# Second attention of a two-block transformer: zero-padded operands, scores of 512 columns, work ordered bank by bank

## The edit

The buffers of keys and values hold one batch instead of a pair, in two slots. The values get a slot of 256 columns for each head of a group, with zeros in the rows of the other heads, so that one product over all 128 rows gives the scores of two heads for 128 score rows: 512 columns, one bank. There are four such units in a group. All steps (scores, maxima, subtraction, exponentials) go unit by unit, with TensorE three units ahead; the context of a group is formed in both halves in one go. The zeros are written once to DRAM from a cleared buffer, and ten transfers of 512 KB clear the two buffers while the first block's experts run. The loads of keys and values are 24 for each of the eight batches; some of VectorE's and TensorE's work for the projections is moved from the end of the first block's experts into the groups. One of the buffers of exponentials moves.

```diff
+UPG = 4
+NU = NG * UPG
+LEAD = 3
...
-        EX = sb("EX", [128, 3, HPG, 2 * S])
-        VS = sb("VS", [128, 2, GPP, S], fp32r)
-        KS = sb("KS", [128, 2, GPP, S], fp32r)
+        EX = sb("EX", [128, 2, HPG, 2 * S])
+        VS = sb("VS", [128, 2, GPB, HPG, S], fp32r)
+        KS = sb("KS", [128, 2, GPB, S], fp32r)
...
+            sp.wait_ge(s["wt_clear"], 1)
+            sp.dma_start(scratch["zero"], WT[:, :, :].rearrange("p r n -> p (r n)")).then_inc(s["zeros_out"], 16)
...
-            def kv_load(p, heads=range(HPG)):
-
-                for r in range(KVR):
-                    sp.wait_ge(kv_out[r], 16 * TPP * (p + 1) // KVR)
-                if p >= 2:
-
-                    sp.wait_ge(s["s1_ps"], HPG * GPP * (p - 1))
+            def kv_load(b, heads=range(HPG)):
+
+                for t in (TPB * b, TPB * b + 1):
+                    sp.wait_ge(kv_out[t % KVR], 16 * (t // KVR + 1))
+                if b < 2:
+                    sp.wait_ge(s["kv_clear"], 16 * N_CLEAR)
+                else:
+
+                    sp.wait_ge(s["s1_ps"], UPG * GPB * (b - 1))
                 for j in heads:
-                    for dst, parts in ((VS, (0, 1, 0)), (KS, (2, 2, 3))):
+                    for dst, parts in ((VS[:, b % 2, :, j, :], (0, 1, 0)), (KS[:, b % 2, :, :], (2, 2, 3))):
                         for n, o in enumerate(parts):
-                            src = scratch["kv"][o, cols(p), :].rearrange(
+                            src = scratch["kv"][o, b * S:(b + 1) * S, :].rearrange(
                                 "(g j d h) c -> j d g (h c)", j=HPG, d=DH, h=2)[j]
-                            sp.dma_start(dst[32 * j + DH * n:32 * j + DH * n + DH, p % 2, :, :].bitcast(fp32), src
-                                         ).then_inc(kv_in[p], 16)
+                            sp.dma_start(dst[32 * j + DH * n:32 * j + DH * n + DH].bitcast(fp32), src
+                                         ).then_inc(kv_in[b], 16)
+
+            def kv_clear(n):
+
+                if n == 0:
+                    sp.wait_ge(s["c0_read"], B)
+                    sp.wait_ge(s["zeros_out"], 16)
+                if n < 2 * GPB:
+                    dst = VS[:, n // GPB, n % GPB, :, :].rearrange("p j s -> p (j s)")
+                else:
+                    dst = KS[:, n - 2 * GPB, :, :].rearrange("p g s -> p (g s)")
+                sp.dma_start(dst.bitcast(fp32), scratch["zero"]).then_inc(s["kv_clear"], 16)
...
                     gate_load(p * E + e)
+                    if p == 0:
+                        kv_clear(e - GR)
+                    if p == 1 and e < GR + 2:
+                        kv_clear(e + GR)
                     if p >= 2 and e == GR + 1:
                         kv_store(p - 2, 0)
                     if p == NP - 1 and e > GR + 1:
-                        kv_load(0, [2 * (e - GR - 2), 2 * (e - GR - 2) + 1])
+                        kv_load(e - GR - 2)
                 if p + 1 < NP:
                     gates_store(p + 1)
                     for e in range(GR):
                         gate_load((p + 1) * E + e)
+                        if p == 0:
+                            kv_clear(e + GR)
                         if p == 2 and e == 1:
                             kv_store(0, 1)
             kv_store(1, 1)
-            kv_load(1)
+            load_experts_1(0)
             kv_store(2)
-            load_experts_1(0)
+            kv_load(2)
             attention_out(0)
-            kv_load(2)
+            kv_load(3)
             attention_out(1)
             load_experts_1(1)
+            kv_load(4)
             attention_out(2)
             kv_store(3)
-            kv_load(3)
+            kv_load(5)
             attention_out(3)
             load_experts_1(2)
+            kv_load(6)
             attention_out(B - 4)
+            kv_load(7)
             attention_out(B - 3)
             gates_store(NP)
...
+                dve.wait_ge(s["zeros_out"], 16)
...
-                if p == NP - 1 and i == 17:
-                    kv(TPP * (p - 1))
-
-            def maxima(g, h):
-
-                bank = bank_s1(g, 2 * h)
-                dve.wait_ge(s["s1_ps"], HPG * g + 2 * h + 2)
-                v.tensor_reduce(nm1[:, g % 4, 2 * h:2 * h + 2, :],
-                                P[:, bank:bank + 2, :].rearrange("p j (h s) -> p (j h) s", h=2),
+
+            def maxima(k):
+
+                dve.wait_ge(s["s1_ps"], k + 1)
+                v.tensor_reduce(nm1[:, k // UPG % 4, k % UPG, :],
+                                P[:, bank_s1(k), :].rearrange("p (j s) -> p j s", j=2),
                                 AX.X, ALU.max, negate=True).then_inc(s["nm1_ready"], 1)
 
             def denominators(g):
-                dve.wait_ge(s["e1_ready"], HPG * (g + 1))
+                dve.wait_ge(s["e1_ready"], UPG * (g + 1))
                 if g >= 4:
                     dve.wait_ge(s["qs_ready"], g - 3)
                 v.reciprocal(rz1[:, g % 4, :, :], Z1[:, g % 4, :, :]).then_inc(s["rz_ready"], 1)
 
-            maxima(0, 0)
-            maxima(0, 1)
-            kv((NP - 2) * TPP + 1)
+            for k in range(LEAD):
+                maxima(k)
             for g in range(NG):
-                if g + 1 < NG:
-                    maxima(g + 1, 0)
+                maxima(UPG * g + LEAD)
                 if g == 0:
                     gate_experts(0, NP - 1)
+                if g in (1, 2, 4, 5):
+                    kv_values((NP - 2) * TPP + (1, 2, 4, 5).index(g))
+                if g in (9, 11, 13, 15):
+                    kv_values((NP - 1) * TPP + g // 2 - 4)
+                if g + 1 < NG:
+                    maxima(UPG * g + LEAD + 1)
                 if g >= 1:
                     denominators(g - 1)
-                if g in (1, 2):
-                    kv(2 * TPP + 1 + g)
-                if g == 3:
+                if g in (1, 2, 4, 5):
+                    kv_parts((NP - 2) * TPP + (1, 2, 4, 5).index(g))
+                if g in (10, 12, 14, 16):
+                    kv_parts((NP - 1) * TPP + g // 2 - 5)
+                if g in (12, 14):
+                    ln_stats(3, 0, g // 2 - 6)
+                if g in (20, 22):
+                    ln_stats(3, 1, g // 2 - 10)
+                if g in (21, 27):
+                    router_logits(1, g // 27)
+                if g + 1 < NG:
+                    maxima(UPG * g + LEAD + 2)
+                if g == 2:
                     add_experts(0, NP - 1)
                 if g in (3, 4):
                     ln_stats(2, NP - 1, g - 3)
                 if g == 5:
                     ln_apply(2, NP - 1)
-                if g in (8, 10, 12, 14):
-                    kv_values((NP - 1) * TPP + g // 2 - 4)
-                if g in (9, 11, 13, 15):
-                    kv_parts((NP - 1) * TPP + g // 2 - 4)
-                if g in (12, 14):
-                    ln_stats(3, 0, g // 2 - 6)
                 if g in (16, 17):
                     ln_apply(3, 0, g - 16)
-                if g in (20, 22):
-                    ln_stats(3, 1, g // 2 - 10)
                 if g == 23:
                     ln_apply(3, 1)
-                if g in (21, 27):
-                    router_logits(1, g // 27)
                 if g in (24, 25, 26):
                     router_weights(1, 0, g - 24)
                 if g in (29, 30, 31):
                     router_weights(1, 1, g - 29)
                 if g + 1 < NG:
-                    maxima(g + 1, 1)
+                    maxima(UPG * g + LEAD + 3)
             denominators(NG - 1)
...
             for g in range(NG):
-                for j in range(HPG):
-                    act.wait_ge(s["f1_ps"], HPG * g + j + 1)
-                    if g >= 4 and j == 0:
+                for i in range(UPG):
+                    k, h = UPG * g + i, i % 2
+                    act.wait_ge(s["f1_ps"], k + 1)
+                    if g >= 4 and i == 0:
                         act.wait_ge(s["c1_ps"], g - 3)
-                    for h in range(2):
+                    for n in range(2):
+                        j = i // 2 * 2 + n
                         last = sc.activation(ex1(g, j)[:, h * S:(h + 1) * S],
-                                             P[:, bank_s1(g, j), h * S:(h + 1) * S],
+                                             P[:, bank_s1(k), n * S:(n + 1) * S],
                                              ACT.Exp, accum_out=Z1[:, g % 4, j, h:h + 1])
                     last.then_inc(s["e1_ready"], 1)
...
-                    project_kv(2 * p - 2)
-
-            def scores(g, half):
-                p = g // GPP
-                if g % GPP == 0:
-                    pe.wait_ge(kv_in[p], 16 * 6 * HPG)
-                heads = (2 * half, 2 * half + 1)
-                for j in heads:
-                    claim(bank_s1(g, j), "e1_ready", HPG * g + j + 1)
+
+            def scores(k):
+
+                g, i = divmod(k, UPG)
+                b = g // GPB
+                if k % (UPG * GPB) == 0:
```

(155 more changed lines are left out.)

## What the kernel has to compute

```python
h = _layernorm(x, axis=-1) * (1 + ca) + sa
x = x + ga * _L1_attn_ref(h, ...)

def _L1_attn_ref(x, Wq, bq, Wk, bk, Wv, bv, temperature):
    b, t, d = x.shape                      # 8, 256, 128
    h = temperature.shape[0]; dh = d // h  # 16 heads of 8
    q = (x @ Wq + bq).reshape(b, h, dh, t)
    k = (x @ Wk + bk).reshape(b, h, dh, t)
    v = (x @ Wv + bv).reshape(b, h, dh, t)
    attn = jnp.einsum('bhdt,bhds->bhts', k, v) * temperature
    attn = jax.nn.softmax(attn, axis=-1)
    out = jnp.einsum('bhdt,bhts->bhds', q, attn)
    return out.reshape(b, t, d)
```

## Baseline

| what | value |
|---|---|
| median of 3 runs | 455.33 us (450.26 to 471.47) |
| span of the profiled execution (the only time given for it) | 457.7 us |
| PE busy | 420.0 us (92%) |
| DVE busy | 352.1 us (77%) |
| ACT busy | 319.1 us (70%) |
| POOL busy | 253.6 us (55%) |
| mean granted TensorE clock | 0.969 |
| moved by DMA | 44.72 MB, 98 GB/s |
| chain that ended last, by engine | PE 26%, DVE 10%, POOL 8%, issue 7%, ACT 3%, DMA 2% |
| TensorE's scores of the second attention, first and last start | 196.8 and 328.7 us |

### Profiler output for the unedited kernel

One profiled execution on the slowest core, in us unless ns is written; L12 is line 12 of the kernel. 1 busy time (PEld: TensorE's weight loads), 2 busy tenths in 40 slices (PEclk: granted clock), 3 DMA queues, 4 the chain that ended last, 5 costly groups with the idle time before them and its releaser, 6 DMA issues.

```text
span 457.7 us, 8077 instructions
## 1 busy us (share of the span) xinstructions
PE 420.0 (92%) x2336; PEld 284.0 (62%) x2336; DVE 352.1 (77%) x859; ACT 319.1 (70%) x930; POOL 253.6 (55%) x277
## 2 busy tenths in 40 slices
PE   8989778899799898979999999999999999999995
PEld 6667566578577576744444444444467777788782
DVE  4768796776998969885978897497855788778763
ACT  4275558789598685755899899699984575675551
POOL 3302237788786785830254456344547875666653
PEclk9899999999999999995999999799999999999998
DMA  6721012132023143646325245501316333433640
GB/s 182 224 66 52 0 55 86 46 95 64 29 95 101 37 141 104 174 100 137 113 56 119 83 121 95 146 13 25 106 24 180 119 131 111 126 114 101 192 121 23
DMA packets 45819, 44.72 MB, mean 98 GB/s; under 512 B 5700, under 2 KB 33932, under 8 KB 45776
## 3 DMA queue, kind: packets, MB, share of 16 engines
q1 hardware_dynamic: 45776, 44.21, 35.2%
HBM read 37.76 MB, written 6.44 MB: 97 GB/s over the span
## 4 chain that ended last, share of the span: by engine, by line
PE 26%; DVE 10%; POOL 8%; issue 7%; ACT 3%; DMA 2%; SPq 0%; POOLq 0%; DVEq 0%; ACTq 0%
POOL hidl L483 7%; PE P L1572 6%; PE P L1581 5%; PE P L1561 4%; DVE nm L928 3%; PE P L1283 3%; PE P L1285 2%; PE P L1284 2%; ACT EX L1207 1%; DVE tmp L993 1%; DMA G<-gate_rows 1%; DVE P L985 1%; PE P L1425 1%; DVE SC L622 1%; PE P L1393 1%
## 5 line engine op out<-in xcount | busy, mean ns | idle before, releaser
L483 POOL TENSOR_TENSOR hidl<-tmp,hidh 128x512 fp32r<-128x512 f32 x116 | 149.4, 1298 | 66.7 <-ACT hidh L1150 60.2
L1150 ACT ACTIVATE hidh<-tmp 128x512 fp32r<-128x512 f32 (+1 forms) x116 | 73.1, 630 | 60.7 <-DVE tmp L993 30.8
L1207 ACT ACTIVATE EX<-P 128x256 f32<-128x256 f32 x256 | 94.7, 392 | 20.6 <-PE P L1572 19.6
L928 DVE TENSOR_REDUCE nm<-P 128x4 fp32r<-128x1024 f32 x64 | 77.3, 1220 | 25.5 <-PE P L1561 24.9
L1283 PE MATMUL P<-XH,WH 128*128 128x512 f32 x172 | 74.6, 433 | 5.4 <-DVE tmp L890 3.5
L1285 PE MATMUL P<-XL,WH 128*128 128x512 f32 x172 | 67.8, 394 | 0.0
L1284 PE MATMUL P<-XH,WL 128*128 128x512 f32 x172 | 67.5, 393 | 0.0
L527 POOL TENSOR_TENSOR qs<-qT,rz 128x128 f32<-128x128 f32 x64 | 25.2, 416 | 73.9 <-DVE rz L936 73.9
L890 DVE TENSOR_TENSOR tmp<-P,G 128x512 f32<-128x512 f32 x64 | 43.3, 685 | 19.5 <-issue 9.6
L1207 ACT ACTIVATION_READ_ACCUMULATOR EX<-P 128x1 f32 x256 | 55.6, 217 | 0.0
L1283 PE MATMUL P<-hidh,WH 128*128 128x512 f32 (+1 forms) x124 | 50.0, 403 | 4.2 <-POOL hidl L483 3.4
(11 more groups left out here) (144 smaller groups left out, 718.4 us busy)
## 6 DMA issues: line engine op xcount, KB each, us to landing
G<-gate_rows SPq DMA_DIRECT2D x56, 256.0 KB, 3.3
kv_parts<-kvs SPq DMA_DIRECT2D x16, 256.0 KB, 3.9
VS<-kv_parts SPq DMA_DIRECT2D x48, 64.0 KB
KS<-kv_parts SPq DMA_DIRECT2D x48, 64.0 KB
G<-gate_rows SPq DMA_DIRECT2D x8, 224.0 KB, 3.0
G<-gate_rows SPq DMA_DIRECT2D x8, 192.0 KB, 3.3
G<-gate_rows SPq DMA_DIRECT2D x8, 160.0 KB, 2.9
X<-in_x SPq DMA_DIRECT2D x4, 256.0 KB, 3.0
```

What stands on the lines that cost most here:

```text
L483: nc.gpsimd.tensor_tensor(hidl[:, u % 4, :], source, hidh[:, u % 4, :].bitcast(fp32), ALU.subtract).then_inc(s["low_ready"], 1)
L928: v.tensor_reduce(nm1[:, g % 4, 2 * h:2 * h + 2, :], P[:, bank:bank + 2, :].rearrange("p j (h s) -> p (j h) s", h=2), AX.X, ALU.max, negat ...
L1150: sc.activation(hidh[k, u % 4, :], source[k], ACT.Copy).then_inc(s["high_ready"], 1)
L1207: last = sc.activation(ex1(g, j)[:, h * S:(h + 1) * S], P[:, bank_s1(g, j), h * S:(h + 1) * S], ACT.Exp, accum_out=Z1[:, g % 4, j, h:h + 1])
```

## A guess before measuring

The prediction took ScalarE and VectorE to hold the second attention at 3.5 us a group or more, with mostly TensorE's waits recoverable. It summed 455 less 10, plus 4, plus 1 to about 449, shaded by 1 for the clock: 448 us, range 438 to 459.

## Measured

The kernel now needs 3.0% more time.

| what | before | after |
|---|---|---|
| median of 4 runs | 453.44 us (450.26 to 471.47) | 464.13 us (462.52 to 467.44) |
| ratio, with 95% interval | | 1.0302 (1.0222 to 1.0383) |
| span of the profiled execution | 457.7 us | 462.3 us (its time 464.08 us) |
| PE, DVE, ACT, POOL busy | 420.0, 352.1, 319.1, 253.6 us | 411.7, 355.4, 318.5, 253.8 us |
| mean granted clock | 0.969 | 0.973 |

The kernel became 3% slower. The ratio leaves out executions of the kernel before that ran in a slower state, so it lies above the 2.4% between the medians, and the profiled execution of before, with its span of 457.7 us, was itself one of those.

What follows compares the result with a forecast made beforehand.

Steps and rivals of the forecast that it cites:

- The products and their price: Second attention, TensorE: 512-column full-array products every 0.23 us, context about 1.0 us, a group near 3.0 us instead of 3.26.
- What the saving is worth: Second attention: mostly through fewer TensorE waits for late maxima, the stage falls from about 127 to 117 us, 10 less.
- floor of 3.5 us a group: Second attention: ScalarE's and VectorE's work keeps the stage from falling under 3.5 us a group, 113 us.
- Two reductions: VectorE, second attention: two of 512 columns cost about 0.1 us more than one of 1024, 6 to 8 us over the attention.
- The stall at the third batch: Second attention: third batch's loads, queued behind stores, land near 235 us, wanted near 230; a stall of about 4 us.
- The sixth batch: Second attention: covered only by the claim that later loads arrive with almost nothing to spare; no time added for it.
- counter-case: Load queue: every batch from the third starts 3 to 4 us late, giving 466 us; slower by over 2% had 0.15.
- The clearing transfers: Transfers of 5 MB that clear the buffers, in a stretch with lightly used queues: priced at 1 us.

## Looking back

### Why the prediction was wrong

The forecast was 448 us (438 to 459), the measured time 464.13 us, 3.0% above the kernel before (interval 2.2 to 3.8%).

**The main cause: loads that stand behind stores in one in-order queue, and side work that stands ahead of ready work in TensorE's order.** The change gives each batch its own loads of keys and values. It puts those of the third and sixth batch behind stores whose values VectorE computes late, and moves TensorE's side work (transposes, projections and routing for the neighbouring stages) from the end of a group to behind its second unit. With the loads put ahead of the stores the kernel took 456.1 us; with only the side work put back, 457.6 us; with both, 450.3 us. The 13.8 us between 464.1 and 450.3 are the loss. And the change has no gain that shows to set against it: the kernel with both repaired, with one score product more in each group, has a ratio of 1.0001 (0.9957 to 1.0045) to the kernel before.

**The products and their price: right.** The forecast took 0.23 us for a full-array product of 512 columns from the last stage, and 1.0 us for the context of a group in one go. The trace of the changed kernel has 0.22 us from start to start and 1.00 us for the context, then 0.34 us from the first product behind the context to the next. The Trainium skill, "TensorEngine Tiling (Array Packing)", section Tiling Modes, states that a change of tiling mode drains the engine; the 0.34 against 0.22 us agree with that.

**What the saving is worth: the step that failed on the gain.** The forecast took the attention from 127 to 117 us, 3.65 us a group, mostly by waits of TensorE that would go. No trace gives the 127: between the first and the last context copy the kernel before took 117.9 us, 3.80 us a group, and with both faults repaired 117.3 us, 3.78 us a group. Its floor of 3.5 us a group for ScalarE and VectorE was wrong too, as an undisturbed group of before took 3.26 us. ScalarE's exponentials, unchanged, already filled that group: ScalarE was busy for all of 3.30 us from 243.4 us on. After the change the undisturbed group is 3.29 us. One more score product of 0.23 us in each of 32 groups left the time at 450.1 us, where 7 us more would have shown TensorE as the limit; a cost of 1 or 2 us is not excluded. What is left above ScalarE's pace are steps such as one of 7.6 us, in which a maximum comes late behind a layer norm on VectorE; the finer units did not remove them. Two reductions take 1.36 us where one took 1.22, 9 us over the attention where 6 to 8 were forecast. The Trainium skill, "Perfetto Trace Analysis", section Identifying the Most-Contended Engine, warns that the matmul busy share is no good measure of how near TensorE is to its limit; here it was 9.88 of 10 us in a stretch that ScalarE filled with 10.00. A small slip besides: 455 less 10, plus 4, plus 1 is 450, not 449.

The profile of before is of an execution with 14 us at half the clock ahead of its first copy, so its 457.7 us can't be set against the 447.7 us of the repaired kernel; that there is no gain rests on the ratio.

**The stall at the third batch: right, and about the right size.** The forecast had the loads behind the stores, landing near 235 us where TensorE wants them near 230, for 4 us. The trace has a gap of 4.55 us ending at 234.55. The two steps between context copies around it took 15.7 us, and 11.2 with the loads put ahead: 4.5 us for the late loads. Before the change they took 8.1. The other 3.1 us are not the loads': with the side work put back as well the two steps still took 11.6 us, and there TensorE waited 1.76 us for a maximum that VectorE took behind a layer norm.

**The sixth batch: a step that failed, a cost put at nothing.** The forecast said that later loads had almost nothing to spare and put none of them in the sum. The loads of the sixth batch, again behind stores, came 3.84 us late, and with the loads put ahead the steps around this gap were 5.4 us shorter. (In the kernel with the extra product the loads of the fourth batch came 0.9 us late too, so the margin was as thin as forecast.) Its counter-case let all six batches from the third on be late, because 24 issues a batch take too long, for 466 us. That this is near the measured 464 is chance: only two were late in the changed kernel, and by their place in the queue. Without any loads from the third batch on the kernel took 455.9 us, 0.2 us from the kernel that has all loads, with those two put ahead.

**The side work: a step that failed, not in the forecast at all.** The change of place had no term, as if it were neutral. In the changed kernel TensorE stood 2.85 us at a back-transposition whose bank VectorE had not freed, 1.7 us at a projection, and 1.4 us at transposes. Moving it all to the end of the group gave 6.6 us, and 5.7 us when the loads were repaired as well; moving only the first two pieces two units later gave 2.4 us, with the loads repaired. Some 2.6 of the 5.7 us came with the granted clock: in the profile of the kernel with only the loads ahead it was at half for 7 us, beginning in this same wait at the back-transposition, and in that of the changed kernel it was not.

**The clearing transfers, priced at 1 us, show no cost.** They are issued between 72 and 106 us. From GpSimd's first to its 64th instruction for the low halves of the experts' hidden values, a stretch that holds all of them, the kernel before took 124.8 us and the changed one 124.7. No run isolated them.

### What to carry to other kernels

When a change shortens an engine's work, first find which engine fills the undisturbed period: here ScalarE did, and TensorE's saving was worth next to nothing. When a change adds or reorders work in an in-order queue, of transfers or of an engine, ask of each item what the item ahead of it waits for; exchanging two pairs of calls was worth 8 us and moving side work behind ready work 6 us, while 144 transfers more or less were worth nothing that shows. Price a stall by what removing it gives, not by comparing its step with another kernel's: the long steps at the third batch are 7.6 us above those of before, and putting the loads on time took 4.5 of it.

### What the runs showed of the hardware

The granted clock fell at TensorE's longest waits. At the gaps of 4.55 and 3.84 us in the changed kernel, and at one of 4.19 us in the kernel with the side work put back, it went to half (1.2 GHz of 2.4) for about 7 us, and in the changed kernel the spacing of products rose from 0.22 to 0.42 us. Shorter waits were followed by it only at times. A wait of 2.86 us came with 7 us at half in two kernels, and the same wait of 2.85 us in the changed kernel, as well as one of 3.13 us in another, with none. In the kernel with both orders repaired the mean granted clock was 0.993, against 0.973 in the changed kernel, so part of what the repairs gave came by the clock; no run separates it.

The queue of SyncE took 8.3 us to issue 24 loads, 0.34 us each, with 64 KB in each before the change and with 32 KB after it. Stores that waited for VectorE's values held it for 18.7 us, and no load behind them was issued in that time.
